# Reordered loads, four look banks and narrower unread matmuls in a four-stage transformer kernel

### Which function is being tuned?

```python
x = x + layernorm(ssm(layernorm(x)))        # projections, causal conv, state-space scan over chunks, gate
x = x + layernorm(ffn(layernorm(x)))        # (silu(x W1) * (x W3)) -> Hadamard transform -> W2
x = x + layernorm(memory(layernorm(x)))     # 8 heads, 256 memory rows, 3 steps of:
#     scores = einsum('bhsd,hnd->bhsn', xi, K) * beta
#     w = entmax15(scores);  xi = einsum('bhsn,hnd->bhsd', w, V)
x = x + layernorm(mla_moe(layernorm(x)))    # 16-head causal attention with rotary parts, then experts:
#     scores = einsum('bqhd,bkhd->bhqk', q, k) * scale, causal mask, softmax, @ v, @ o_w
#     out = h + shared expert + top-2 of 7 routed experts
```

### Which lines change?

The loads move out of the first program block into the state-space block, in a new order. Rows of the first batch come first, then three small tensors, then the two weights of the stage, then the other rows of `x`, then everything else. Each engine waits for what it needs, and the Hadamard transform of `w2` on GpSimd now waits until the first batch's rows are normalised. In the memory stage the unread matmul has 256 columns instead of 512. In the last stage the looks of group 0 use four banks instead of two, `seen` has four slots, and unread matmuls of 256 columns on the full array are added: two ahead of every fourth look of group 0, one ahead of every second look of the other groups. With 12 looks in a group and 4 groups in each of 4 batches, that is (6 + 3 x 6) x 4 = 96 added.

```diff
@@ load_block: the sync part is taken out @@
-def load_block(nc, T, dram):
+def load_block(nc, T):
...
-            sp.dma_start(T["X"][:], dram["x"]).then_inc(T["s_x"], 16)
-            for name in LOAD_SSM:
-                sp.dma_start(T[name][:], dram[name]).then_inc(T["s_ssm"], 16)
...
@@ ssm_block @@
+        @block.sync
+        def _(sp):
+            sp.dma_start(X[:, 0:TPB, :], dram["x"][:, 0:TPB, :]).then_inc(T["s_x"], 16)
+            for name in LOAD_SMALL:
+                sp.dma_start(T[name][:], dram[name]).then_inc(T["s_small"], 16)
+            for name in LOAD_SSM:
+                sp.dma_start(T[name][:], dram[name]).then_inc(T["s_ssm"], 16)
+            sp.dma_start(X[:, TPB:, :], dram["x"][:, TPB:, :]).then_inc(T["s_xs"], 16)
+            for name in LOAD_FFN:
+                sp.dma_start(T[name][:], dram[name]).then_inc(T["s_ffn"], 16)
+            for name in LOAD_MEM:
+                sp.dma_start(T[name], dram[name]).then_inc(T["s_mem"], 16)
+            for name in LOAD_MOE:
+                sp.dma_start(T[name][:], dram[name]).then_inc(T["s_moe"], 16)
...
-            dve.wait_ge(T["s_x"], 16)
-            dve.wait_ge(T["s_ssm"], 16 * len(LOAD_SSM))
-            dve.wait_ge(a_ready, 1)
-            dve.tensor_scalar(neg_a[:], neg_a[:], -1.0, None, ALU.mult)
             def row_stats(b):
+                dve.wait_ge(T["s_x"] if isinstance(b, int) and b == 0 else T["s_xs"], 16)
...
             row_stats(0)
             normed_rows(0)
+            dve.wait_ge(T["s_small"], 16 * len(LOAD_SMALL))
+            dve.wait_ge(a_ready, 1)
+            dve.tensor_scalar(neg_a[:], neg_a[:], -1.0, None, ALU.mult)
             steps_and_conv(0)
@@ gpsimd @@
-            pool.wait_ge(T["s_ssm"], 16 * len(LOAD_SSM))
...
             row_rstd(0)
+            pool.wait_ge(T["s_small"], 16 * len(LOAD_SMALL))
             pool.wait_ge(T["s_ffn"], 16 * len(LOAD_FFN))
+            pool.wait_ge(xn_ready, 1)
@@ scalar and tensor: they wait for s_small instead of s_ssm at their start @@
...
             columns(0)
+            pe.wait_ge(T["s_ssm"], 16 * len(LOAD_SSM))
             projections(0, True)
@@ memory_block, tensor, transpose @@
                     for _ in range(WARM[p]):
-                        pe.matmul(bank[:, TB + p % 2, :], ident[:], G1[:, 0, :, :].rearrange("p k n -> p (k n)"),
-                                  start=True, stop=True)
+                        pe.matmul(bank[:, TB + p % 2, 0:NMEM], ident[:], G1[:, 0, 0, :], start=True, stop=True)
@@ experts_block @@
-        seen = sb("e_seen", [P, 2, S])
+        seen = sb("e_seen", [P, 4, S])
...
+        def look_bank(g, n):
+
+            return LOOK + n % (2 if g else 4)
...
-                    last = dve.tensor_tensor_reduce(out=seen[:, n % 2, c0:c0 + width], in0=bank[LOOK + n % 2][:, c0:c0 + width],
+                    last = dve.tensor_tensor_reduce(out=seen[:, n % 4, c0:c0 + width], in0=bank[look_bank(g, n)][:, c0:c0 + width],
...
+            def keep_clock(o, count):
+
+                for _ in range(count):
+                    pe.matmul(o[:, 0:2 * P], ident[:], cos_t[:, 0:2 * P], start=True, stop=True)
+
             def look(b, g, n):
...
-                if n >= 2 or g:
+                if g:
                     pe.wait_ge(R["max"], at(b, NG * NL, g * NL + n - 1))
+                elif n >= 4:
+                    pe.wait_ge(R["max"], at(b, NG * NL, n - 3))
+                if n % (2 if g else 4) == 0:
+                    keep_clock(bank[look_bank(g, n)], 1 if g else 2)
                 for i, c0 in LOOKS[n // 4]:
-                    last = pe.matmul(bank[LOOK + n % 2][:, c0:c0 + (i + 1) * P], QT[hp, g, i * P:(i + 1) * P],
+                    last = pe.matmul(bank[look_bank(g, n)][:, c0:c0 + (i + 1) * P], QT[hp, g, i * P:(i + 1) * P],
                                      KT[hp, g, 0:(i + 1) * P], start=True, stop=True)
@@ the lists of loads @@
-LOAD_SSM = ("vec", "ident", "tri", "w_in", "w_out")
+LOAD_SMALL = ("vec", "ident", "tri")
+LOAD_SSM = ("w_in", "w_out")
```

More of the change, by code:

```diff
@@ L68, in norm_stats @@
     return dve.bn_aggr(mv, stats)
-def load_block(nc, T, dram):
+def load_block(nc, T):
     with nc.Block() as block:
-        @block.sync
-        def _(sp):
-            sp.dma_start(T["X"][:], dram["x"]).then_inc(T["s_x"], 16)
-            for name in LOAD_SSM:
-                sp.dma_start(T[name][:], dram[name]).then_inc(T["s_ssm"], 16)
[L81 to L86, removed]
         @block.gpsimd
@@ L101, in _, with ssm_block @@
                 sp.dma_start(T[name][:], dram[name]).then_inc(T["s_exp"], 16)
-def ssm_block(nc, T):
+def ssm_block(nc, T, dram):
     X, ident, tri, vec, w_in, w_out = (T[n] for n in ("X", "ident", "tri", "vec", "w_in", "w_out"))
@@ L420, in _ @@
         def _(act):
-            act.wait_ge(T["s_ssm"], 16 * len(LOAD_SSM))
+            act.wait_ge(T["s_small"], 16 * len(LOAD_SMALL))
             act.activation(neg_a[:], col("A_log"), ACT.Exp).then_inc(a_ready, 1)
@@ L492, in _ @@
         def _(pe):
-            pe.wait_ge(T["s_ssm"], 16 * len(LOAD_SSM))
+            pe.wait_ge(T["s_small"], 16 * len(LOAD_SMALL))
             def columns(b):
@@ L2067, in program @@
     with ExitStack() as keep:
-        for name in ("s_x", "s_ssm", "s_ffn", "s_mem", "s_moe", "s_exp", "s_out"):
+        for name in ("s_x", "s_xs", "s_small", "s_ssm", "s_ffn", "s_mem", "s_moe", "s_exp", "s_out"):
             T[name] = keep.enter_context(nc.semaphore(name))
@@ L2081, in program @@
             T["fly"] = layer0.enter_context(nc.sbuf_tensor("fly", [P, HT, D], F32))
-            load_block(nc, T, dram)
+            load_block(nc, T)
             if upto >= 1:
-                done = ssm_block(nc, T)
+                done = ssm_block(nc, T, dram)
             if upto >= 2:
```

### What does the profiler show before the change?

The page is one execution under the profiler, slowest core; times in us unless marked ns, Lnnn a source line. Parts: engine busy times, 40 slices in busy tenths (PEclk is TensorE's granted clock), DMA queues, the critical chain, the costliest instruction groups (busy, mean ns, idle before and its releaser), DMA issues. The chain is left out here.

```text
span 2305.8 us, 25400 instructions
## 1 busy us (share of the span) xinstructions
PE 1940.7 (84%) x7578; PEld 1213.4 (53%) x7578; DVE 1407.1 (61%) x3603; ACT 1058.9 (46%) x2485; POOL 661.9 (29%) x1988
## 2 busy tenths in 40 slices
PE   2878777999858899889988988878899899889878
PEld 1445444555646568557655865533444444445434
DVE  3665765222359998999999899823335435334524
ACT  0432432111249998998899889710220220231121
POOL 2323323000034544554445444311110111011110
PEclk9787888999989999999999999977598689579668
DMA  6000000000100000000000000000000000000000
GB/s 229 1 0 0 0 0 0 0 0 0 55 0 1 1 1 1 1 1 1 1 1 1 1 1 1 1 0 0 1 1 10 1 1 0 10 1 0 10 1 9
DMA packets 6442, 19.89 MB, mean 9 GB/s; under 512 B 942, under 2 KB 3694, under 8 KB 5039
## 3 DMA queue, kind: packets, MB, share of 16 engines
q1 hardware_dynamic: 6318, 18.43, 2.2%
HBM read 16.33 MB, written 2.10 MB: 8 GB/s over the span
## 5 line engine op out<-in xcount | busy, mean ns | idle before, releaser
L1275 ACT ACTIVATE mem_arena<-mem_arena,r_shift 128x256 f32<-128x256 f32 x864 | 385.1, 510 | 28.4 <-POOL r_shift L1214 28.3
L1045 DVE BATCH_NORM_STATS2 r_moments<-mem_arena 128x6 f32<-128x512 f32 x576 | 379.8, 690 | 20.9 <-ACT mem_arena L1275 18.3
L1786 ACT ACTIVATE e_PT<-e_banks 128x2048 f32<-128x2048 f32 (+1 forms) x48 | 76.5, 1593 | 354.9 <-PE e_banks L1910 354.9
L1354 PE MATMUL r_bank<-G,r_wT 128*128 128x256 f32 x1024 | 227.6, 380 | 6.8 <-ACT mem_arena L1275 5.9
L1364 PE MATMUL r_bank<-G,ident 128*128 128x512 f32 x384 | 217.4, 650 | 15.0 <-ACT r_wT L1301 14.0
L1543 DVE CUSTOM_DVE_ANT_0 e_seen<-e_banks,mask_q 128x512 f32<-128x512 f32 (+3 forms) x256 | 115.0, 488 | 176.1 <-PE e_banks L1889 175.5
L1354 PEld LDWEIGHTS r_bank<-G,r_wT 128*128 128x128 f32 x1024 | 191.5, 190 | 36.0 <-issue 10.5
L1889 PE MATMUL e_banks<-e_KT,e_QT 32*128 32x384 f32 (+3 forms) x512 | 186.7, 711 | 25.8 <-DVE e_NM L1543 22.7
L1022 DVE MAX8 r_top<-r_bank 128x8 f32<-128x256 f32 x384 | 147.4, 408 | 28.2 <-PE r_bank L1354 27.8
L1889 PEld LDWEIGHTS e_banks<-e_KT,e_QT 32*128 32x128 f32 x512 | 87.2, 284 | 125.3 <-DVE e_NM L1543 88.1
L1371 PEld LDWEIGHTS r_bank<-ident,mem_arena 128*128 128x128 f32 x576 | 72.3, 150 | 151.3 <-DVE mem_arena L1061 116.3
(11 more groups left out here) (296 smaller groups left out, 3557.3 us busy)
## 6 DMA issues: line engine op xcount, KB each, us to landing
w<-in_w SPq DMA_DIRECT2D x3, 1024.0 KB, 14.3
X<-in_x SPq DMA_DIRECT2D x1, 2048.0 KB, 8.5
out_x<-X SPq DMA_DIRECT2D x4, 512.0 KB, 3.0
w_in<-in_w_in SPq DMA_DIRECT2D x1, 1156.0 KB, 9.2
mem_arena<-in_wq SPq DMA_DIRECT2D x1, 1024.0 KB, 17.2
mem_arena<-in_wo SPq DMA_DIRECT2D x1, 1024.0 KB, 20.8
gate<-in_gate SPq DMA_DIRECT2D x1, 1024.0 KB, 4.8
up<-in_up SPq DMA_DIRECT2D x1, 1024.0 KB, 6.9
```

Source lines behind the costliest of these rows:

```text
L1045: last = dve.bn_stats(moments[:, a.lane, 2 * p:2 * p + 2, :].rearrange("p two c -> p (two c)"), u[a.lane][:, 2 * p:2 * p + 2, :].rearrange ...
L1275: last = act.activation(u[a.lane][:, h, :], u[a.lane][:, h, :] if k else scores[:, h, :], ACT.Relu, bias=shift[:, a.lane, h:h + 1])
L1354: last = pe.matmul(scores[:, h, :], lhs, (G1 if a.first else G2)[:, h, i, :], start=i == 0, stop=i == 1)
L1786: act.activation(PT[w][:], banks[:, WAVE:WAVE + 4, 0:width], ACT.Exp).then_inc(R["pt"], 1)
```

### What were the times without the change?

| what | value |
|---|---|
| median of 3 runs | 2315.86 us (2310.85 to 2316.06) |
| profiled execution, its own time | 2307.6 us |
| profiled execution, span | 2305.8 us |
| mean granted TensorE clock | 0.864 |
| PE (TensorE matmul) busy | 1940.7 us, 84% |
| DVE (VectorE) busy | 1407.1 us, 61% |
| ACT (ScalarE) busy | 1058.9 us, 46% |
| POOL (GpSimd) busy | 661.9 us, 29% |

### Faster or slower?

The kernel now needs 4.2% less time.

The changed kernel takes 2217.07 us, the median of 4 runs (2211.98 to 2223.13), against 2315.96 us before (also 4 runs). The ratio is 0.9575, with a 95% interval of 0.9541 to 0.9609: 98.9 us came off.

A forecast was written before the change was run, and what follows sets the result against it. It took three limits: SyncE's load issue at the start, VectorE in the memory stage, and TensorE, mostly at the lower clock, in the attention. 2316 - 27 - 5 - 15 = 2269 us, range 2225 to 2308.

The forecast's parts named there:

- The loads: Start of the kernel: first projections at about 12 us, 34 us off, 7 us charged to the convolution; net -27 us.
- The memory stage: Memory stage: VectorE is the limit, so half-width unread matmuls free 80 to 100 us of TensorE but bring only -5 us.
- The attention: Last stage: TensorE is the limit, mostly at the lower clock; full-array matmuls hold it up over half the time, -15 us.
- the end points: Attention: about -65 us if the higher clock holds throughout, about +45 us if it never does.
- the -15: Attention: the amount taken between -65 and +45 us, expecting something over half of the clock held.
- The 10 us that the prediction gave the lone looks: Attention: with the clock held throughout, the lone looks fall from 16 us to about 10.
- Two sums behind the end points: Attention: 96 added matmuls cost 43 to 86 us; groups from 26 to some 19 and lone looks to about 10 give -65.
- The feared way to slower: Attention clock stays at half, +45 us, and memory stage loses clock in places, +20: about 2354 us; slower, chance 0.08.

### Why the time ended where it did, and where the prediction went wrong

The changed kernel is 98.9 us faster, and this gain has three parts that hardly touch each other. The largest, about 46 us by the profiles, is in the attention: the last stage went from 787.4 to 741.4 us, and most of that is TensorE's clock, whose mean rose from 0.76 to 0.89. Without the unread matmuls the clock stayed at 0.75, and the stage took 33 us more and the kernel 29 us more. The second part is the start, 24.4 us with the moved loads alone. The third is the memory stage, 24.4 us by the profiles with the unread matmuls at half width. The gain in the attention comes from two edits: unread matmuls on the full array, and four look banks, on which four looks run at once. Each was run without the other, beside the rest of the change:

| attention | kernel | last stage | its clock |
|---|---|---|---|
| two banks, no unread (before) | 2316.0 us | 787.4 us; 794.6 with the loads moved | 0.76; 0.75 |
| two banks, unread | 2272.0 us | 798.5 us | 0.83 |
| four banks, no unread | 2246.5 us | 774.5 us | 0.75 |
| four banks, unread (the change) | 2217.1 us | 741.4 us; 750.8 and 739.4 with another unread width in the memory stage | 0.89; 0.88, 0.89 |

The first row lacks the other parts of the change too, so the rows are to be compared by the last stage. Where the same code of that stage ran in several kernels, it scattered by 7 to 11 us. The unread matmuls on two banks make it 4 to 11 us longer, which is within that scatter, the four banks alone 13 to 20 us shorter, and both together 37 to 55 us shorter: more than the sum of the two. Over the four batches, the lone looks (the stretches at the start of a batch in which only looks run) take 63 us before, 82 with two banks and unread matmuls, 40 with four banks alone and 44 with both. The groups with looks mixed into other work take 276, 270, 289 and 259 us in the same order; in further profiles of the same code, 285 for the first and 263 and 254 for the last. So the lone looks gain from the banks and the mixed groups from the unread matmuls. Why the mixed groups gain less with two banks is not shown. A clock lost in the lone looks ahead is not enough to explain it: on two banks the first batch had its lone looks at 0.50 and its mixed groups in 59.1 us, and in the changed kernel the fourth batch had them at 1.00 and 68.9 us.

What raised the clock here was matmuls on all 128 rows of the array, not a busy engine. With the same unread matmuls on 32 rows of the array the kernel took 2307.5 us, 90 us more than on 128 rows, and TensorE was busy for 79.6 of 86.9 us in the mixed groups of the first batch at a granted clock of 0.50, its 1.2 GHz level. On 128 rows the same groups took 58.6 us at 0.94, mostly at 2.4 GHz. The Trainium skill, "TensorE: Matmul & The Clock Gate", section "Part 1: The HAM clock gate", says that the gate is set by how busy the engine has been recently. By busy time alone this trace does not agree, as the 86.9 us stretch shows; the measurement decides.

The prediction, point by point:

- **The loads: right.** It said that the first projections would start at about 12 us instead of 46.2, that the transform on GpSimd would then slow the convolution by 7 us, and that 27 us would remain. The projections start at 13.2 us, five convolution operations take 9.8 us instead of 3.9 with more behind them, and the stage ends 26.2 us earlier. In the seven profiles with moved loads it took 367.0 to 375.7 us instead of 393.2, so 17.5 to 26.2 less, and the changed kernel's is the best of them. With the loads moved alone the kernel took 2291.0 us, 24.4 less.
- **The memory stage: right direction, size missed.** It said that VectorE is the limit there, so that TensorE time set free is worth only 5 us. It was worth 24.4 us: in four profiles with 256 columns the stage took 852.5 to 856.0 us, and in three with 512 columns 880.4 us each, one of them the changed kernel with 512 columns put back. The step that failed is reading "VectorE 280.6 of 300 us busy" as "TensorE is off the path". The engines pass units of work around, and what was gained is the time in which VectorE waited: over the stage its busy time fell by 3.6 us, from 784.2 to 780.6, and its idle time by 20.8. The unread matmul stands directly ahead of transposes that others wait for: ScalarE's wait for them fell from 36.5 to 17.4 us, VectorE's wait for ScalarE's data from 18.3 to 9.8, and its wait for TensorE's scores from 27.8 to 21.1. The amount set free was over-estimated too, which makes the gain the more telling: the prediction said 80 to 100 us of TensorE, and the group of unread matmuls fell by 72.7 us (217.4 to 144.7) and TensorE's busy time in the stage by 49.2. The prediction also feared that the stage might lose its clock. It did lose some, 0.96 to 0.90, and gained all the same; with no unread matmul the clock fell to 0.85 and the stage took 876.9 us, almost what it took before.
- **The attention: right direction, size missed.** It put the end points at -65 us if the clock held and +45 us if it did not, and took -15 us as the middle. The stage became 46 us shorter where the clock mostly held, and with the same matmuls on 32 rows it took 836.2 us, 49 us more than before, although four banks were in. The step that failed is the -15: it treated the unread matmuls as one bet on the clock and gave the four banks no worth of their own. Four looks of 32 rows lie in four different bands of the array, and with a bank for each they run at the same time. The banks alone bring 13 us or more. The 10 us that the prediction gave the lone looks at a held clock came with the banks alone, 9.6 to 10.1 us, in the first batch at a clock of 0.50: right by number, but by another way. The clock of the lone looks holds better with the banks: in the last two batches it is 1.00 with four banks and unread matmuls, and 0.59 with two. Two sums behind the end points do not come out as written. Half of the 1.13 us of a 512-column matmul is 0.57 and not 0.45 us, so 96 of them are 54 to 108 us and not 43 to 86; where they did not raise the clock they cost 61.7 us. And twelve groups of 26 us that fall to 19, with four stretches from 16 to 10, would give 108 us and not 65; the mean mixed group took 23 us before, with which it is 72.
- **The range.** The two sizes, 19 and 31 us too small, make up nearly all of the 52 us by which the central 2269 us missed, and put the time below the lower end of 2225 us. The feared way to slower, no clock in the attention and a lost clock in the memory stage, did not come.

What stays open: the unread matmuls of the lone looks and those of the mixed groups were not tried apart, nor any number of rows between 32 and 128. Two of the four batches still take 26.2 and 27.7 us for their first mixed group, for 17.4 and 17.5 in the other two. Which batches do changes from one profile of the same attention code to the next (25.0, 26.1, 17.5 and 25.1 us in another), and what sets it was not isolated. The split of the timed gain for the memory stage is loose: with 512 columns put back the median was 14.5 us higher, but two of four executions were as fast as the changed kernel, and the 24.4 us rests on the stage times of seven profiles.

### What carries over to other kernels?

Count the array rows of a busy TensorE before you call it well used: where small-row matmuls fill the time, look at the granted clock of the stretch, and try a few unread matmuls over the full array, timing them with and without. Find their width by trying both less and more, since here 0 and 512 columns cost 21 and 24 us of stage time against 256. That an engine is 94% busy in a ring of engines is no proof that another engine's work is free; look for what stands right ahead of the operations that others wait for. And try edits that may need each other in all four combinations: here the unread matmuls gained nothing on two banks and 33 us on four.

### What did the runs show of the hardware?

**Four bands at once.** At the same granted clock of 0.50, eight records of looks on four banks took the time of four on two banks. First the kernel with four banks and no unread matmuls, then the kernel before:

```profile
1529.64 2.09 PE L1906 MATMUL e_banks<-e_KT,e_QT 32*128 32x512 f32 x8 [2.12 <-POOL e_QT L1725]
```

```profile
1577.31 2.08 PE L1889 MATMUL e_banks<-e_KT,e_QT 32*128 32x512 f32 x4 [2.12 <-POOL e_QT L1715]
```

The Trainium skill, "TensorE: Matmul & The Clock Gate", section "Part 3: Packing small matmuls — row/col tiling", says that small matmuls placed in different 32x32 tiles of the array run concurrently in it. By that section, the trace agrees: 2.09 us for four looks against 2.08 for two.

**A busy TensorE at the lower clock.** A stretch that was 92% busy, nearly all of it with matmuls on 32 rows or 32 columns, stayed at 0.50 for 87 us. With its unread matmuls on 128 rows instead of 32, equal in number and columns, it took 58.6 us at 0.94.

**A faster stage at a lower clock.** The memory stage ran 24.4 us shorter while its clock went from 0.96 to 0.90. With no unread matmuls the clock was lower still, 0.85, and the stage 20.9 us longer than that. So a mean clock alone did not tell which kernel was faster.
